# Metaformer block: one PSUM bank per head for both score passes, the replication matmuls inside the last pair, memsets after the maxima, and the tap weights made earlier

**Profiler page.** One profiled execution on the slowest core, in us unless ns is written; L12 is line 12 of the kernel. 1 busy time (PEld: TensorE's weight loads), 2 busy tenths in 40 slices (PEclk: granted clock), 3 DMA queues, 4 the chain that ended last, 5 costly groups with the idle time before them and its releaser, 6 DMA issues.

```text
span 40.5 us, 897 instructions; the slowest of 8 cores (39.8 to 40.5 us)
## 1 busy us (share of the span) xinstructions
PE 36.9 (91%) x306; PEld 30.0 (74%) x306; DVE 25.3 (62%) x98; ACT 20.7 (51%) x55; POOL 18.5 (46%) x37
## 2 busy tenths in 40 slices
PE   1999999999999997999999999999999999999600
PEld 1243478996777894779599899737999999999500
DVE  0868677288999999204444597095510789996500
ACT  0391370467877479698030599624693355333000
POOL 3997650596000799999999800550079000000000
PEclk9999999999999999999999999999999999999999
DMA  0190649997989950100000000000000000000021
GB/s 0 16 157 7 125 54 209 213 145 159 289 220 238 255 193 20 24 0 0 0 0 0 0 0 8 16 0 0 0 0 0 0 0 0 0 0 0 0 57 40
DMA packets 1828, 2.47 MB, mean 61 GB/s; under 512 B 720, under 2 KB 1584, under 8 KB 1824
## 3 DMA queue, kind: packets, MB, share of 16 engines
q1 hardware_dynamic: 1616, 2.34, 26.0%
q10 hardware_dynamic: 208, 0.09, 1.4%
HBM read 2.33 MB, written 0.10 MB: 60 GB/s over the span
## 4 chain that ended last, share of the span: by engine, by line
PE 89%; ACT 3%; issue 1%; DVE 1%
PE ps L637 17%; PE ps L877 13%; PE ps L726 6%; PE ps L834 5%; PE ps L748 4%; PE ps L865 4%; PE ps L666 4%; PE ps L866 3%; PE ps L868 3%; PE ps L673 3%; PE ps L715 3%; ACT probs L357 3%; PE ps L739 2%; PE ps L806 2%; PE ps L756 1%; PE ps L675 1%
## 5 line engine op out<-in xcount | busy, mean ns | idle before, releaser
L637 PE MATMUL ps<-const-bfloat16-1.0 128*128 128x512 bf16 (+2 forms) x21 | 7.7, 494 | 0.8 <-PEq L990 0.8
L877 PE MATMUL ps<-w_sb,hid 128*128 128x96 f32 x48 | 6.6, 269 | 0.0
L417 ACT ACTIVATE hid<-ps 128x256 f32<-128x256 f32 x12 | 4.5, 383 | 3.7 <-PE ps L868 3.7
L877 PEld LDWEIGHTS ps<-w_sb,hid 128*128 128x128 f32 x48 | 6.1, 191 | 0.0
L637 PEld LDWEIGHTS ps<-const-bfloat16-1.0 128*128 128x128 bf16 x21 | 2.7, 131 | 3.4 <-issue 2.8
L357 ACT ACTIVATE probs<-ps 128x512 f32<-128x512 f32 (+1 forms) x10 | 4.4, 512 | 1.1 <-PE ps L739 1.1
L504 DVE TENSOR_REDUCE row_max<-ps 128x4 fp32r<-128x1024 f32 x4 | 4.6, 1206 | 0.0
L865 PE MATMUL ps<-t_hi,w_hi 97*128 97x256 f32 x12 | 4.2, 353 | 0.0
L314 POOL TENSOR_TENSOR w_lo<-w_sb,w_hi 97x384 fp32r<-97x384 f32 x4 | 4.0, 1001 | 0.3
L726 PE MATMUL ps<-neg_ident,row_max 64*128 64x128 f32 x32 | 3.3, 283 | 0.4 <-ACT probs L357 0.2
L866 PE MATMUL ps<-t_hi,w_lo 97*128 97x256 f32 x12 | 3.3, 281 | 0.0
(11 more groups left out here) (163 smaller groups left out, 82.9 us busy)
## 6 DMA issues: line engine op xcount, KB each, us to landing
w_sb<-in_w SPq DMA_DIRECT2D x1, 672.0 KB, 8.3
w_sb<-in_w SPq DMA_DIRECT2D x1, 576.0 KB, 9.0
upc_sb<-in_upc SPq DMA_DIRECT2D x1, 248.0 KB, 4.3
b_sb<-in_b SPq DMA_DIRECT2D x1, 192.0 KB, 9.0
choose_b<-in_choose SPq DMA_DIRECT2D x1, 112.0 KB, 3.2
ind_b<-in_ind SPq DMA_DIRECT2D x1, 104.0 KB, 2.1
small_sb<-in_small SPq DMA_DIRECT2D x1, 103.7 KB, 3.4
out<-acc SPq DMA_DIRECT2D x2, 48.0 KB, 1.5
```

The source lines that it names most:

```text
L417: nc.scalar.activation(hid[:, n, :], bank(UP[n % len(UP)])[:, 0:TOK], ACT.Gelu).then_inc(hid_done, 1)
L637: nc.tensor.matmul(bank(k)[:, 0:blocks * P], ones(P), ones(blocks * P), start=True, stop=True)
L877: ins = nc.tensor.matmul(bank(Y[e][c])[:, C * c:C * c + C], hid[:, n, P * c:P * c + P], w2_sb[:, n, :], start=(j == 0 and (c == 0 or Y[e][ ...
```

**Timings so far.**

| | value |
|---|---|
| time, median of 3 runs | 42.03 us |
| the profiled execution: time / span of its slowest core | 42.2 us / 40.5 us |
| spans of the eight cores | 39.8 to 40.5 us |
| granted TensorE clock, mean of a core | 0.994 to 1.000 |
| TensorE busy | 36.9 us (91%) |
| VectorE, ScalarE, GpSimd busy | 25.3, 20.7, 18.5 us |
| chain that ended last, by engine | PE 89%, ACT 3%, DVE 1%, issue 1% |
| three memsets before the maxima (L497 to L499) | 0.30, 0.30, 0.08 us |
| mean of the pointwise weights (L378, ACT) | 0.28 us and 0.19 us for its sum, from 13.24 us on |
| idle time of ACT before its first stacked copy (L352) | 0.44 us, up to 10.29 us |
| tap weights on GpSimd (L306) | 2.61 us for five, 14.40 to 17.01 us |

**Computes.**

```python
# x: (8, 16, 16, 96), one image a core; 8 heads of d = 12; 4 x 4 windows of 4 x 4 pixels
y = ln_c(x)                                        # layer norm over the 96 channels
xc = mean of y over each window                    # 16 coarse tokens
q, k, v = xc @ qkv_w.T ;  attn = q k^T * d**-0.5   # coarse attention
idx = top_k(attn, 4) ;    xo = softmax(attn) v     # 4 windows for each window and head
Q, K, V = y @ qkv_w.T                              # 256 fine tokens
a2 = softmax(Q Kg^T * d**-0.5), over the 64 keys of the 4 chosen windows
yo = a2 Vg
xn = dwconv3x3(xo repeated 4 x 4 over each window, dwx_w) + dwx_b
z  = dwconv3x3(0.5 * xn + 0.5 * yo, dw_w) + dw_b
x  = x + (z @ pw_w.T + pw_b)
t  = ln_t(x)
p  = softmax(t @ gate_w + gate_b), the best 2 of 4 experts kept and renormalised
out = x + sum over e of p[e] * (gelu(t @ w1[e] + b1[e]) @ w2[e] + b2[e])
```

**Modification.** Both score passes of a head use one bank (`SCORES`), and the wait for `exp_done` 2 goes. The replication goes to bank 0 and to the place between `lower(3, 0)` and `scores_b(3)`, behind a wait for `exp_done` 1. `lower(0, 0)` stands before `scores_a(2)` and not behind it. The three memsets on VectorE stand behind the maxima. GpSimd makes the tap weights before `xo_diag`, and ScalarE takes their mean before `stacked(0)`. The banks of the later stages (`CONV`, `ZMAP`, `XT2`, `GATE`, `Y`, `PV`) are given out anew.

```diff
--- before.py
+++ after.py
@@ -184,12 +184,12 @@
 
         XT, POOLED, COARSE, VPROJ = (4, 5), 1, 6, 7
         KQ, STACK = (2, 3), (4, 5, 2, 3)
-        SCORE_A, SCORE_B, PV = (0, 1, 4, 5, 2, 3, 6, 7), (0, 1, 4, 5, 0, 1, 2, 3), (7, 4)
+        SCORES, REPLICA, PV = (0, 1, 4, 5, 2, 3, 6, 7), 0, (1, 4)
         VC_AT, SC_AT = TOK, 2 * NWIN
-        CONV, ZMAP = (0, 1), (COARSE, 3)
-        XT2, GATE, UP = (6, 7), 0, (2, 3, 4, 5)
-
-        Y = [(0, 0), (1, 1), (6, 6), (7, UP[0])]
+        CONV, ZMAP = (6, 7), (2, 3)
+        XT2, GATE, UP = (0, 1), 6, (2, 3, 4, 5)
+
+        Y = [(6, 6), (7, 7), (0, 0), (1, UP[0])]
         WARM_FIRST, WARM_LATER = 7, 5
 
         x_in = [sem(f"x_in_{c}") for c in range(CHUNKS)]
@@ -293,10 +293,6 @@
                 nc.gpsimd.tensor_scalar(x_mid[:, c, 0:C], xs[:, c, :], mean_var[:, c, 0:1], None, ALU.subtract).then_inc(x_centred, 1)
             nc.gpsimd.tensor_copy(x_mid[:, :, AT_MEAN:COLS], mean_var[:, :, 0:1]).then_inc(x_columns, 1)
 
-            pool.wait_ge(xo_scaled, 1)
-            pool.wait_ge(ind_in, 16)
-            nc.gpsimd.tensor_tensor(xo_diag[:, :, :], xo_own[:, :, :], own_head.unsqueeze(2).to_broadcast([P, HEADS, D]),
-                                    ALU.mult).then_inc(xo_done, 1)
             pool.wait_ge(small_in, 16)
             pool.wait_ge(pw_mean_done, 1)
             nc.gpsimd.tensor_scalar(pw_mid[:, 0:C], pw_sb, pw_mid[:, AT_MEAN:COLS], None, ALU.subtract).then_inc(pw_centred, 1)
@@ -305,6 +301,10 @@
             for n, k in enumerate(PE_TAPS):
                 nc.gpsimd.tensor_scalar(tap_w[:, n, :], pw_mid[0:C, :], small_sb[0:C, S_DW + k:S_DW + k + 1], None,
                                         ALU.mult).then_inc(taps_ready, 1)
+            pool.wait_ge(xo_scaled, 1)
+            pool.wait_ge(ind_in, 16)
+            nc.gpsimd.tensor_tensor(xo_diag[:, :, :], xo_own[:, :, :], own_head.unsqueeze(2).to_broadcast([P, HEADS, D]),
+                                    ALU.mult).then_inc(xo_done, 1)
 
             pool.wait_ge(w1_in, 16)
             for e in range(EXPERTS):
@@ -353,7 +353,7 @@
 
             def exp_chunks(h, some):
                 act.wait_ge(b_psum, h + 1)
-                scores = bank(SCORE_B[h]).rearrange("p (c q) -> p c q", c=CHUNKS)
+                scores = bank(SCORES[h]).rearrange("p (c q) -> p c q", c=CHUNKS)
                 nc.scalar.activation(probs[:, h, some, :], scores[:, some, :], ACT.Exp, scale=SCALE).then_inc(exp_done, 1)
 
             def exps(h):
@@ -365,6 +365,8 @@
             act.wait_ge(top_neg_done, 1)
             nc.scalar.activation(ec[:, :], bank(COARSE)[:, SC_AT:SC_AT + NWIN], ACT.Exp, bias=top_neg[:, 0:1], scale=COARSE_SCALE,
                                  accum_out=ec_sum[:, 0:1]).then_inc(ec_done, 1)
+            act.wait_ge(small_in, 16)
+            nc.scalar.activation(pw_part[:, :], pw_sb, ACT.Copy, scale=1.0 / C, accum_out=pw_mid[:, AT_MEAN:COLS]).then_inc(pw_mean_done, 1)
             stacked(0)
             stacked(1)
 
@@ -374,8 +376,6 @@
             act.wait_ge(xo_psum, 1)
             nc.scalar.activation(xo_own[:, :, :].rearrange("p h d -> p (h d)"), bank(COARSE)[:, 0:C], ACT.Identity,
                                  scale=ec_rec[:, 0:1]).then_inc(xo_scaled, 1)
-            act.wait_ge(small_in, 16)
-            nc.scalar.activation(pw_part[:, :], pw_sb, ACT.Copy, scale=1.0 / C, accum_out=pw_mid[:, AT_MEAN:COLS]).then_inc(pw_mean_done, 1)
             for h in range(HEADS - 2):
                 exps(h)
 
@@ -494,24 +494,24 @@
             nc.vector.tensor_copy(ecT[:, :], bank(COARSE)[0:NWIN, 0:P]).then_inc(ecT_done, 1)
             dve.wait_ge(ec_done, 1)
             nc.vector.reciprocal(ec_rec[:, :], ec_sum[:, :]).then_inc(ec_rec_done, 1)
+
+            def maxima(h, heads):
+                dve.wait_ge(a_psum, h + heads)
+                some = ps[:, SCORES[h]:SCORES[h] + heads, :].rearrange("p b (c k) -> p (b c) k", c=CHUNKS)
+                nc.vector.tensor_reduce(row_max[:, h:h + heads, :].rearrange("p h c -> p (h c)"), some, AX.X, ALU.max).then_inc(a_max, heads)
+
+            for t in range(PAIRS):
+                maxima(2 * t, 2)
             nc.vector.memset(z_mid[:, :, :], 0.0).then_inc(z_zero, 1)
             nc.vector.memset(z_left[:, :, :], 0.0).then_inc(z_zero, 1)
             nc.vector.memset(g_prob[:, :, :], -1.0).then_inc(g_set, 1)
 
-            def maxima(h, heads):
-                dve.wait_ge(a_psum, h + heads)
-                some = ps[:, SCORE_A[h]:SCORE_A[h] + heads, :].rearrange("p b (c k) -> p (b c) k", c=CHUNKS)
-                nc.vector.tensor_reduce(row_max[:, h:h + heads, :].rearrange("p h c -> p (h c)"), some, AX.X, ALU.max).then_inc(a_max, heads)
-
-            for t in range(PAIRS):
-                maxima(2 * t, 2)
-
             dve.wait_ge(rep_psum, 1)
             dve.wait_ge(upc_in, 16)
             dve.wait_ge(upb_in, 16)
-            nc.vector.tensor_tensor(up_a[:, :], bank(COARSE)[:, 0:C], upc_sb[:, U_W:U_W + C], ALU.mult).then_inc(up_a_done, 1)
+            nc.vector.tensor_tensor(up_a[:, :], bank(REPLICA)[:, 0:C], upc_sb[:, U_W:U_W + C], ALU.mult).then_inc(up_a_done, 1)
             rows = slice(0, TAPS_B * NWIN)
-            nc.vector.tensor_tensor(upb_sb[rows, B_W:B_W + C], bank(COARSE)[rows, P:P + C], upb_sb[rows, B_W:B_W + C],
+            nc.vector.tensor_tensor(upb_sb[rows, B_W:B_W + C], bank(REPLICA)[rows, P:P + C], upb_sb[rows, B_W:B_W + C],
                                     ALU.mult).then_inc(up_a_done, 1)
 
 
@@ -712,7 +712,7 @@
                 for c in range(CHUNKS):
                     for h in (2 * t, 2 * t + 1):
                         rows, _ = head_rows(h)
-                        ins = nc.tensor.matmul(bank(SCORE_A[h])[:, TOK * c:TOK * c + TOK], kq_st[rows, t, 1, P * c:P * c + P],
+                        ins = nc.tensor.matmul(bank(SCORES[h])[:, TOK * c:TOK * c + TOK], kq_st[rows, t, 1, P * c:P * c + P],
                                                kq_st[rows, t, 0, :], start=True, stop=True)
                         if c == CHUNKS - 1:
                             ins.then_inc(a_psum, 1)
@@ -722,7 +722,7 @@
                 for c in range(CHUNKS):
                     for h in (2 * t, 2 * t + 1):
                         at = HALF * ((h + 1 - own) % 2)
-                        dst = bank(SCORE_B[h]).rearrange("p (c q) -> p c q", c=CHUNKS)
+                        dst = bank(SCORES[h]).rearrange("p (c q) -> p c q", c=CHUNKS)
                         ins = nc.tensor.matmul(dst[:, :, P * c + at:P * c + at + HALF], row_max[at:at + HALF, h, c:c + 1].to_broadcast([HALF, P]),
                                                neg_ident[at:at + HALF, at:at + HALF].unsqueeze(1).to_broadcast([HALF, CHUNKS, HALF]),
                                                start=(c == 0 and not own), stop=False, skip_group_check=True)
@@ -736,7 +736,7 @@
                 for c in range(CHUNKS):
                     for h in (2 * t, 2 * t + 1):
                         rows, _ = head_rows(h)
-                        ins = nc.tensor.matmul(bank(SCORE_B[h])[:, TOK * c:TOK * c + TOK], kq_st[rows, t, 0, P * c:P * c + P],
+                        ins = nc.tensor.matmul(bank(SCORES[h])[:, TOK * c:TOK * c + TOK], kq_st[rows, t, 0, P * c:P * c + P],
                                                kq_st[rows, t, 1, :], start=False, stop=True, skip_group_check=True)
                         if c == CHUNKS - 1:
                             ins.then_inc(b_psum, 1)
@@ -769,11 +769,11 @@
             pe.wait_ge(ecT_done, 1)
             pe.wait_ge(vc_done, 1)
             nc.tensor.matmul(bank(COARSE)[:, 0:C], ecT[:, :], vc[:, :], start=True, stop=True).then_inc(xo_psum, 1)
-            pe.wait_ge(kq_ready, PAIRS)
-            scores_a(2)
             pe.wait_ge(neg_ready, 1)
             pe.wait_ge(a_max, 2)
             lower(0, 0)
+            pe.wait_ge(kq_ready, PAIRS)
+            scores_a(2)
             scores_b(0)
             pe.wait_ge(a_max, 4)
             lower(1, 0)
@@ -782,18 +782,18 @@
             scores_a(3)
             scores_b(1)
             pe.wait_ge(a_max, 6)
-            pe.wait_ge(exp_done, 2)
             lower(2, 0)
             scores_b(2)
             pe.wait_ge(a_max, HEADS)
             lower(3, 0)
-            scores_b(3)
             pe.wait_ge(xo_done, 1)
             pe.wait_ge(upc_in, 16)
+            pe.wait_ge(exp_done, 1)
             flat = xo_diag[:, :, :].rearrange("p h d -> p (h d)")
-            nc.tensor.matmul(bank(COARSE)[:, 0:C], upc_sb[:, U_REP:U_REP + P], flat, start=True, stop=True)
-            nc.tensor.matmul(bank(COARSE)[0:TAPS_B * NWIN, P:P + C], upc_sb[:, U_REP + P:U_REP + P + TAPS_B * NWIN], flat,
+            nc.tensor.matmul(bank(REPLICA)[:, 0:C], upc_sb[:, U_REP:U_REP + P], flat, start=True, stop=True)
+            nc.tensor.matmul(bank(REPLICA)[0:TAPS_B * NWIN, P:P + C], upc_sb[:, U_REP + P:U_REP + P + TAPS_B * NWIN], flat,
                              start=True, stop=True).then_inc(rep_psum, 1)
```

(1 more changed line is left out.)

**Outcome.** The edit saved 0.7% of the run time.

| | before | after |
|---|---|---|
| time, median of 6 runs | 42.08 us (42.03 to 42.16) | 41.81 us (41.73 to 41.89) |
| span of the slowest core in the profile | 40.5 us | 40.2 us |
| coarse matmul (L771) to first transposed value (L756) | 7.72 us | 7.51 us |

The ratio is 0.993, with a 95% interval of 0.991 to 0.9951: faster by 0.27 us. The forecast was 41.4 us (41.1 to 41.8), a gain of 0.6 to 0.7 us. The way was right, the size less than half of it.

The account below looks back on a forecast made before the run. TensorE was taken as the bound, VectorE's maxima as the next: 0.37, 0.20 and 0.23 give at most 0.80 us, both bounds 0.7 to 0.8. Less a little for gaps and slip: 41.4 us, range 41.1 to 41.8.

Parts of the forecast that it names:

- The 0.80 us: TensorE's most possible gain: bank wait 0.37, pair 0's gap 0.20, pair 3's gap 0.23 us.
- the bank wait: TensorE idle before heads 4 and 5, which reuse the banks of heads 0 and 1; removing it gains 0.37 us.
- the time behind the last maximum: From the maxima's end at about 16.2 us, TensorE needs about 1.4 us; values begin at about 17.65, not 18.43.
- the two bounds: TensorE's work and VectorE's four maxima, the next bound, both give nearly the same gain, 0.7 to 0.8 us.
- the gap in the first pair: TensorE idle between the halves of pair 0's `lower`; `scores_a(2)` fills it, 0.20 us.
- the replication fills the gap: Between the halves of pair 3's `lower`, the moved replication fills 0.23 us of TensorE idle; its 0.58 us of matmuls stay.
- ScalarE has slack: On ScalarE the earlier mean fits an idle stretch, and the last exponentials end before the last values need them.
- the memsets: Without them ahead, VectorE's maxima start at about 11.6 instead of 11.81 us and end at about 16.2, not 16.39.
- The reordered tap weights on GpSimd: GpSimd's reorder costs nothing, as the diagonal is ready long before its matmul.
- ScalarE's early mean: The mean taken earlier on ScalarE fits in an idle stretch.
- Everything behind: Work behind the values is released by TensorE and should move up with it.
- The strongest way to the other side: Early mean delays scores and maxima, replication waits for exponentials or diagonal, pipeline gaps eat the rest: 42.2 us.

**Why the prediction was wrong in its size.**

**What the gain was, and where the rest went.** The change gave 0.27 us (42.08 to 41.81 us) where 0.6 to 0.7 were forecast. The main cause is VectorE. Its four maxima over the scores take 4.6 us without a pause, and once TensorE no longer waited for the PSUM banks that ScalarE's exponentials free, it waited for the maxima in every pair of heads. With the maxima over half of the elements the changed kernel took 41.34 us, 0.47 us less. The same edit in the kernel before gave 0.1 us or less (42.02 beside 42.12 us). So the bound moved over, and took most of the gain. On the stretch from the coarse matmul to the first transposed value the change is worth 0.21 us with full maxima (7.72 to 7.51 us) and 0.70 us with halved ones (7.67 to 6.97 us). The 0.80 us that the forecast allowed for TensorE is near that, but not term by term, as the replication below shows.

**Right: the bank wait was real. Wrong: its worth.** The forecast read the 0.37 us ahead of the third pair as a wait for ScalarE's exponentials, though the bracket named VectorE. It was: the exponentials left the chain. But with the new banks alone the time fell by 0.15 us only (41.96 beside 42.11 us), and the stretch by 0.14 us. The forecast booked the whole 0.37.

**The step that failed: the time behind the last maximum.** The forecast named VectorE as the next bound, and its end of the maxima, 16.2 us, was met (16.20 us; counted from the coarse matmul it is 0.07 us later than forecast). From there to the first values it booked "about 1.4 us", for the two halves of `lower` (the matmuls that subtract the maxima), the replication between them and the last scores. They took 1.81 us (16.20 to 18.01 us). The chain has 0.18 us until its row of the first half begins, then 0.32 for that half, 0.66 for the replication, 0.37 for the second half and 0.28 for the scores. With halved maxima, where TensorE has its maxima in time, the same four pieces took 1.49 us, the first half 0.17 of them. So 0.32 us of the 1.81 go with the full maxima, and the forecast gave them no price: the first half behind its maximum is 0.15 us longer, and for 0.18 us TensorE still finishes the scores of the third pair, which the earlier waits have made late. The hand-overs from VectorE are paid by TensorE alone. VectorE ran without a pause, while the first halves of `lower` lost 0.19, 0.09, 0.14 and 0.15 us in the four pairs. The forecast called the two bounds, TensorE and VectorE, nearly equal and took either one; where both are that near, such waits come on top.

**Wrong: the gap in the first pair.** The forecast booked 0.20 us for the scores of the third pair put between the two halves of the first `lower`. The gap between the halves went, but the first half, which had these scores ahead of it, now stands right behind the coarse matmul and waits for the first maximum, with 0.26 us of idle time ahead of its weight loads. From the end of the coarse matmul to the end of the first pair's transposed scores it was 1.51 us before, 1.35 us in the changed kernel and 1.18 us with halved maxima. The later pairs then waited for maxima of their own.

**Wrong: the replication fills the gap.** 0.23 us were booked for it. With the replication alone put back the time was the same 41.81 us, and the stretch 0.05 us shorter. The gap between the halves turned into one of 0.16 us behind the replication, the replication itself grew from 0.58 to 0.66 us, and the last exponentials came later against the values.

**Wrong: ScalarE has slack.** The forecast let the last exponentials end before the weighting needs them. They start only after the last scores, ScalarE idled 0.55 us before, and the weighting waited 0.23 and 0.35 us in its weight loads; in the chain it took 1.94 us where it took 1.81. With the replication put back it took 1.81 us again. So the values began 0.34 us earlier against the coarse matmul and not 0.78, and took 0.13 us longer: that is the 0.21 us that the stretch fell by.

**Right: the memsets and what is off the path.** In the changed kernel memsets ahead of the maxima hold the end: put back, the time rose to 42.06 us, by 0.25 us. The stretch has 0.12 us of that; behind the stretch nothing changed, and ahead of it the cores scatter by 0.5 to 0.7 us in every kernel, so the rest is not placed. The reordered tap weights on GpSimd and ScalarE's early mean cost nothing that shows: the traces of the two kernels run alike up to the first scores but for 0.08 us that were there before the change acts. Everything behind moved up, as forecast. On the stretch the parts add up: 0.14 us from the banks, added to the kernel before, and 0.12 from the memsets, less 0.05 for the replication, both taken back in the changed kernel, are the 0.21 that it fell by. As the parts come from two kernels, this is a check and no proof. The new order of `lower` and scores in the first pair and the tap weights were not run alone, so their share is not shown.

The strongest way to the other side, a delay of the first stacked copy by the early mean, did not come about: the mean had ended when the copy began, at its old place against the coarse matmul and with 0.18 us of idle time left before it.

**The rate of the maxima, and the new gap.** 1024 elements a lane took 1.21 us and 512 took 0.69 us, so 512 more cost 0.52 us, 1.02 ns each. The Trainium skill's page "VectorE: DVE Perf Modes", section "Why PSUM operands drop a tier", caps fp32 operands in PSUM at the 1x mode, which is one element a cycle, and the page's clock is 0.96 GHz. That makes 1.04 ns an element, an estimate from the Trainium skill's page, and the traces agree. The gap of 0.16 us stands between a replication matmul of 128 rows and the next weight load of 64 rows. The Trainium skill's page "TensorEngine Tiling (Array Packing)", section "Key Properties", says that changing the tiling mode drains TensorE. The gap would fit that, but no run here takes that switch alone, so its cause is not shown.

**What to carry to other kernels.**

Before a wait is booked at its full length, look for the releaser that comes next: here the maxima were next in line, and the 0.37 us were worth 0.15. Where the path crosses from one engine to another, their busy times don't add up to it; price the hand-overs (here 0.57 us of TensorE's time in four pairs), and shorten the engine that never pauses, as the halved maxima did for 0.5 us. And before independent work is put into a short gap, look at who waits for what stands behind it: here the gap of 0.23 us was paid for with later exponentials and a new gap.

**What the runs showed beyond that.**

The label of a wait can be off: before the third pair the bracket in the kernel before names VectorE for 0.37 us, yet maxima of half the length left that wait in place. The two replication matmuls took 0.58 us ahead of the weighting and 0.66 us between the halves of `lower`, with the same instructions. And the eight cores, with different images, agree within 0.04 us on a stretch of 7.7 us, and the work behind it took 17.52 to 17.55 us on every core of all eight kernels' traces. So differences of 0.05 us can be read from one trace each, where the whole-kernel times, spread over 0.2 us and more, say nothing.
